# A graph-attention kernel whose input x is loaded in two halves from two queues

## The chip, the core and the metric

The kernel runs on one core of a Trainium2 chip. The metric is the device time of one execution in microseconds (us), lower is better. Times of whole executions are medians of several runs; the profile is of one execution.

## What is computed

There are 8192 nodes with 64 features in `x`, an adjacency matrix `adj` of 8192 x 8192 int32 (256 MB, nearly all zeros, with a full diagonal), a 64 x 64 matrix `W` and a vector `a` of 128 numbers. The reference, cut to what matters:

```python
h = x @ W
f1 = h @ a[:64, 0]
f2 = h @ a[64:, 0]
e = leaky_relu(f1[:, None] + f2[None, :], 0.01)
e = where(adj > 0, e, -1e12)
h_prime = softmax(e, axis=1) @ h
out = layernorm(x + elu(h_prime))      # over the 64 features
```

## The kernel before, in words

The leaky ReLU is linear on each side of zero, so the exponential of a score is a product of a factor of the row and a factor of the column on either side. The kernel therefore needs, per entry of `adj`, only the mark (edge or not) and the sign of f1 + f2. The rows are cut into S = 8 super blocks of 1024, the columns into 8 chunks of 1024. In each step d (32 of a super block, 256 columns each) TensorE turns 8 blocks of marks (L870), VectorE splits them with the signs into edges of positive and of negative score (L623, L629), and TensorE multiplies both with the weighted parts of h (L886). ScalarE makes the signs (L496). VectorE also ORs all marks into `seen` (L652), which checks at the end that the matrix holds only 0 and 1.

**Loading of adj.** GpSimd issues 68 transfers of `adj` (L366); each casts int32 to one byte on its way into `marks`, which holds one whole super block (64 KB per partition). So 10 transfers fill it at the start: 4 of 512 KB as written for the first two chunks, and 6 of 1024 KB. A transfer for a later super block is issued from inside the loop, once TensorE has turned and VectorE has looked at what lay there. GpSimd works in program order: it waits for both copies of W (the wait `pool.wait_ge(w_loaded, 32)` ahead of the first load), issues the 10 loads, waits for `q` and for VectorE's first parts, makes the weighted parts of h with `weigh` (L246, L247, L251), issues the two loads for the first chunks of the second super block, adds up h (`sum_of_h`: L408, L399, the all-reduce of L410), and then issues the next four loads.

**The start.** Three other transfers fill small tables. SyncE loads all of `x` (2048 KB, L331) with one transfer into `x_all`, whose 16 groups of 512 nodes lie side by side. ScalarE's queue loads W twice (16 KB each, L464 and L465; the second copy is for the lower half of the partitions) and `a` (L467). TensorE then works through a list in order, each item into one bank of PSUM that VectorE or ScalarE copies out in turn (even items VectorE, odd items ScalarE): `wt` (W transposed, L832), `wa` (W times a, L836), eight items `xt` (each four transposes of x, L842), sixteen items `h` (each two matmuls of x and W, L849), then two items of f1 spread over the partitions (L821). An item waits for its inputs: `wt` for both copies of W, `wa` for `a`, each `xt` for `x_loaded`. Behind the list come the maximum of f2, the exponentials `q` (ScalarE), the first parts (VectorE) and GpSimd's `weigh`.

`x_all` is read again later, where x is added to the result: on GpSimd for the super blocks 0 to 6 (L444), on VectorE for the last (L739), each behind a wait for `x_loaded`.

Of the kernel before, what the change touches and what calls it, by code (L numbers as in the profile page):

```python
# [7 lines left out]
P = 128  # L8
# [13 lines left out]
HALF = T // 2  # L22
# [10 lines left out]
def gat_layer(nc, x, adj, W, a, out):  # L33
    N, F = x.shape
    S = N // ROWS
    NB = N // P
# [17 lines left out]
    with ExitStack() as ctx:  # L54
        def sb(name, shape, dt):
            return ctx.enter_context(nc.sbuf_tensor(name, shape, dt))

        def sem(name):
            return ctx.enter_context(nc.semaphore(name))
# [34 lines left out]
        x_all = sb("x_all", [P, 2 * S, HALF, F], F32)  # L94
# [23 lines left out]
        xT = parts[:].rearrange("p t k c -> p (t k c)")[:, 0:NB * F * 2].bitcast(F32)  # L118


        x_loaded, w_loaded, a_loaded = sem("x_loaded"), sem("w_loaded"), sem("a_loaded")
        adj_loaded = [[sem(f"adj_loaded{m}{half}") for half in range(2)] for m in range(CH // 2)]
        end_loaded = [[sem(f"end_loaded{c}{half}") for half in range(2)] for c in range(4)]
        seen_made = sem("seen_made")
# [33 lines left out]
        def flat(rows):  # L158

            return rows[:].rearrange("p (g e) f -> p g (e f)", e=HALF)  # L160

        def hold(eng, signal, value):

            if isinstance(value, int):
                eng.wait_ge(signal, value)
            else:
                eng.wait_ge(signal, value).then_inc(passed[eng], 1)
# [153 lines left out]
        def where_needed(eng, general):  # L321

            eng.wait_ge(flag_ready, 1)
            with eng.If(eng.value_load(flag[0:1, 0:1], min_val=0, max_val=1) > 0):
                general()

        block = ctx.enter_context(nc.Block())

        @block.sync
        def _(sp):  # L330
            sp.dma_start(x_all[:].rearrange("p g e f -> p g (e f)"), x.rearrange("(g p e) f -> p g (e f)", p=P, e=HALF)) \  # L331
                .then_inc(x_loaded, 16)
            sp.wait_ge(last_out, 1)
            sp.dma_start(out_rows[S - 1], flat(dev)).then_inc(dev_free, 16)
            sp.wait_ge(dev_free, 16 * S)

            def general():
                rows_of = [v.rearrange("(g p e) c -> g p e c", p=P, e=HALF) for v in (adj, x, out)]
                with sp.Fori(0, NB // HALF) as g:
                    with sp.Fori(0, HALF) as e:  # L340
                        t = g * HALF + e
                        adj_rows, x_rows, out_rows = (
                            v[bass.ds(g, 1), :, bass.ds(e, 1)].rearrange("g p e c -> p (g e c)") for v in rows_of)
                        sp.dma_start(g_adj, adj_rows).then_inc(g_adj_loaded, 16)
                        sp.dma_start(g_x, x_rows).then_inc(g_x_loaded, 16)
                        hold(sp, g_out_ready, t + 1)
                        sp.dma_start(out_rows, g_dev).then_inc(g_stored, 16)

                        hold(sp, g_stored, t * 16 + 16)

            where_needed(sp, general)

        @block.gpsimd
        def _(pool):
# [50 lines left out]
            def sum_of_h():  # L405

                half = NB // 2
                link(nc.gpsimd.tensor_tensor(tree[:], h[:, 0:half], h[:, half:NB], ALU.add))  # L408
                link(fold(half, F1))
                nc.gpsimd.partition_all_reduce(hsum[:, 0], tree[:, 0], P, RADD).then_inc(hsum_ready, 1)  # L410

            def sum_of_squares():

                part = NB // 4
                pool.wait_ge(hsum_ready, 1)
                for i in range(4):
                    rows = h[:, part * i:part * i + part, 0:F]
                    into = slice(0, part) if i == 0 else slice(part, 2 * part)
                    link(nc.gpsimd.tensor_tensor(tree[:, into, 0:F], rows, rows, ALU.mult))  # L419
                    if i:  # L420
                        link(nc.gpsimd.tensor_tensor(tree[:, 0:part, 0:F], tree[:, 0:part, 0:F], tree[:, part:2 * part, 0:F],  # L421
                                                     ALU.add))
                fold(part, F).then_inc(squares_ready, 1)

            for s in range(S):
                for c in range(CH):
                    if s == 0 and c == 2:
                        sum_of_h()
                    if s == 2 and c == 7:
                        sum_of_squares()  # L430
                    if s and c == 0:
                        pool.wait_ge(high_free, s * AB + AB)
                        pool.wait_ge(low_free, s * AB + AB)
                        pool.wait_ge(ab_ready, 1)
                        pool.wait_ge(hsum_ready, 1)
                        aggregate(nc.gpsimd, link, s - 1).then_inc(agg_ready, 1)
                    if s and c == 2:
                        pool.wait_ge(recip_ready, s)
                        ratio(nc.gpsimd).then_inc(ratio_ready, 1)
                    if s and c == 4:  # L440
                        rows = block_rows(s - 1)
                        pool.wait_ge(x_loaded, 16)
                        pool.wait_ge(above_ready, s)
                        link(nc.gpsimd.tensor_tensor(rows, rows, num, ALU.add))  # L444
                        pool.wait_ge(exp_ready, s)
                        nc.gpsimd.tensor_tensor(rows, rows, below, ALU.add).then_inc(y_ready, 1)  # L446
                    if s and c == 6:
                        pool.wait_ge(seed_ready, s)
                        newton(nc.gpsimd, link, var, rstd, work)
                        normed(nc.gpsimd).then_inc(out_ready, 1)  # L450
                    if s + 1 < S and alone_at(s + 1, c) is not None:
                        load(s + 1, c, 1)
                    elif s + 1 < S and c % 2:
                        load(s + 1, c - 1, 2)
# [5 lines left out]
        def _(act):  # L460
# [4 lines left out]
            act.dma_start(w_in[F:2 * F, :], W).then_inc(w_loaded, 16)  # L465
            with nc.allow_non_contiguous_dma(reason="128 numbers"):
                act.dma_start(a_in[:, :], a.rearrange("(c f) o -> f (c o)", c=2)).then_inc(a_loaded, 16)  # L467
            act.wait_ge(consts_ready, 1)
            act.wait_ge(w_loaded, 32)
            for r in range(2):  # L470
# [85 lines left out]
        def _(dve):  # L556
# [178 lines left out]
            split()  # L735
            dve.wait_ge(above_ready, S)
            rows = block_rows(S - 1)
            dve.wait_ge(x_loaded, 16)
            link(nc.vector.tensor_tensor(rows, rows, num, ALU.add))  # L739
            dve.wait_ge(exp_ready, S)  # L740
            link(nc.vector.tensor_tensor(rows, rows, below, ALU.add))
# [75 lines left out]
        def _(pe):  # L817
# [9 lines left out]
            for n, (what, g) in enumerate(products):  # L827
                bank = acc[:, n % BANKS]
                if n >= BANKS:
                    taken(pe, n - BANKS)  # L830
                if what == "wt":
                    last = nc.tensor.transpose(bank[0:F, 0:F], w_in[0:F, :], ident[0:F, 0:F])  # L832
                elif what == "wa":
                    taken(pe, number[("wt", 0)])
                    pe.wait_ge(a_loaded, 16)
                    last = nc.tensor.matmul(bank[:, 0:2], wt2[:].rearrange("f r k -> f (r k)"), a_in[:, :],  # L836
                                            start=True, stop=True)
                elif what == "xt":
                    pe.wait_ge(x_loaded, 16)
                    for i in range(4):  # L840
                        u = 4 * g + i
                        last = nc.tensor.transpose(bank[:, P * i:P * i + P],  # L842
                                                   x_all[:, u // 2, 2 * (u % 2):2 * (u % 2) + 2].rearrange("p e f -> p (e f)"), ident[:])
                elif what == "h":
                    taken(pe, number[("xt", g // 2)])
                    taken(pe, number[("wa", 0)])
                    pe.wait_ge(w_placed, 1)
                    for i in range(2):
                        last = nc.tensor.matmul(bank[:, 2 * (F + 2) * i:2 * (F + 2) * (i + 1)], xT[:, P * (2 * g + i):P * (2 * g + i + 1)],  # L849
                                                wblk[:].rearrange("p r f -> p (r f)"), start=True, stop=True)  # L850
                else:
                    pe.wait_ge(f12c_ready, 1)
                    if g == 0:
                        pe.wait_ge(stat_ready, 1)
                        nc.tensor.transpose(f1wide[0:1, 1, 0:P], stat[:], ident[:]).then_inc(stat_turned, 1)
                    last = spread_f1(acc[:, n % BANKS], f12c[:, 4 * g:4 * g + 4, 0:1].rearrange("p t o -> p (t o)"))
                last.then_inc(product_made, 1)
# [124 lines left out]
```

## Time and profile before

| | us |
|---|---|
| median of 3 runs (lowest to highest) | 698.31 (696.58 to 698.4) |
| the profiled execution: its own time | 698.27 |
| the profiled execution: span from first to last instruction | 696.5 |
| TensorE (PE) busy in the span | 622.5 |
| mean granted TensorE clock | 0.973 |

PE is TensorE's matmuls, PEld its weight loads, DVE is VectorE, ACT is ScalarE, POOL is GpSimd, SP is SyncE. Names with a q (ACTq, POOLq) are an engine's sequencer, which issues transfers. A time in brackets behind a row of the timeline is the idle time ahead of it on its engine, and what ended that. GB/s counts what was written, so a transfer that casts int32 to one byte reads four times as much. The DMA share can go a little over 1.

### The profile page before, as it was taken

The numbers are of one execution on the slowest core, as the hardware profiler recorded it, in microseconds if no ns is written. First come the engines' busy times: TensorE is split into PE (matmuls) and PEld (weight loads), VectorE is DVE, ScalarE is ACT, GpSimd is POOL, SyncE is SP. The second block draws the span as 40 slices with busy tenths as digits, with TensorE's granted clock in tenths as the row PEclk, the third lists the DMA queues.
The fourth block names the chain that finished last, engine by engine and source line by source line (L and its number), as shares of the span: only waits on it lengthen the run. The fifth ranks groups of instructions, "written<-read, shape, count | busy, mean of one in ns | idle before, by whom it ended". The sixth has DMA issues, their size and how long they took to land.

```text
span 696.5 us, 23362 instructions
## 1 busy us (share of the span) xinstructions
PE 622.5 (89%) x10470; PEld 615.4 (88%) x10470; DVE 590.2 (85%) x977; ACT 568.6 (82%) x597; POOL 262.8 (38%) x306
## 2 busy tenths in 40 slices
PE   4788779999999998999989998999989989899960
PEld 4688779999999998999989998999989989899960
DVE  3679999889988998889968897789968888698986
ACT  2696767999969994999959995899959997699920
POOL 4199963332352239812352212512324203511200
PEclk9999999999999999999999999999999999999995
DMA  8999999999999999999999999999999999999300
GB/s 163 106 109 109 108 108 97 108 108 109 109 118 109 108 109 118 108 110 109 115 112 109 109 108 118 108 109 109 108 118 109 109 109 119 109 109 107 32 16 17
DMA packets 40550, 72.86 MB, mean 105 GB/s; under 512 B 1536, under 2 KB 9728, under 8 KB 40448
## 3 DMA queue, kind: packets, MB, share of 16 engines
q0 software_dynamic: 35904, 67.11, 96.0%
q1 hardware_dynamic: 2336, 2.36, 1.1%
q10 hardware_dynamic: 2208, 1.87, 1.0%
q8 instruction: 83, 1.36, 0.7%
q14 instruction: 19, 0.16, 0.1%
HBM read 270.57 MB, written 2.10 MB: 391 GB/s over the span
## 4 chain that ended last, share of the span: by engine, by line
PE 61%; DMA 14%; DVE 10%; issue 6%; POOL 5%; another core or an unknown queue 2%; ACT 2%; ACTq 0%; DVEq 0%; POOLq 0%
PE acc L886 48%; DMA marks<-in_adj_dram 13%; PE turned L870 12%; DVE edges L629 2%; DVE edges L623 2%; DVE seen L652 2%; POOL tree L419 1%; POOL tree L421 1%; PE acc L821 1%; ACT signs L496 1%; DMA w_in<-in_L_gnn_W_dram 1%; POOL marks L366 1%; ACT raw L462 1%; POOL tree L399 0%
## 5 line engine op out<-in xcount | busy, mean ns | idle before, releaser
L496 ACT ACTIVATE signs<-f1row,f2huge 128x1024 fp8e4<-128x1024 f32 x512 | 538.7, 1148 | 21.3 <-DVE edges L623 19.7
L886 PE MATMUL acc<-parts,edges 128*128 128x130 f16 x8192 | 513.5, 221 | 6.2 <-DVE edges L623 3.3
L886 PEld LDWEIGHTS acc<-parts,edges 128*128 128x128 fp8e5 x8192 | 481.3, 98 | 7.8 <-DVE f1row L565 4.3
L623 DVE TENSOR_TENSOR edges<-turned,signs 128x512 int32<-128x512 int32 x256 | 175.8, 687 | 68.7 <-PE turned L870 62.7
L652 DVE TENSOR_TENSOR seen<-seen,marks 128x512 int32<-128x512 int32 x256 | 215.8, 843 | 0.3
L870 PE MATMUL turned<-ident,marks 128*128 128x128 bf16 x2048 | 157.1, 220 | 33.9 <-DMA marks<-in_adj_dram 20.3
L629 DVE TENSOR_TENSOR edges<-turned,edges 128x512 int32<-128x512 int32 x256 | 174.7, 682 | 0.3
L870 PEld LDWEIGHTS turned<-ident,marks 128*128 128x128 bf16 x2048 | 125.2, 98 | 38.7 <-DVE edges L629 24.5
L366 POOL DMA_DIRECT2D marks<-in_adj_dram x68 | 52.7, 777 | 266.7 <-DVE seen L652 229.8
L462 ACT COPY raw<-acc 128x390 f32<-128x390 f32 (+1 forms) x48 | 18.3, 458 | 66.8 <-PE acc L886 65.9
L257 POOL TENSOR_TENSOR sums<-raw 128x520 f32<-128x520 f32 x7 | 8.0, 1146 | 42.0 <-issue 42.0
L246 POOL TENSOR_TENSOR sums<-h,q 128x520 f32<-128x520 f32 (+1 forms) x15 | 17.9, 1192 | 15.7 <-DVE parts L251 15.7
L302 POOL TENSOR_TENSOR tiny<-tiny 128x8 f32<-128x8 f32 x21 | 5.7, 272 | 35.6 <-DVE tiny L297 34.5
L251 POOL TENSOR_TENSOR parts<-sums,parts 128x520 f16<-128x520 f32 (+1 forms) x15 | 18.4, 1228 | 1.2
L565 DVE COPY f1row<-acc 128x512 f32<-128x512 f32 x15 | 10.4, 691 | 9.6 <-PE acc L821 9.5
L821 PE MATMUL acc<-ident,f12c 128*128 128x128 f32 x128 | 18.2, 289 | 0.0
L247 POOL TENSOR_TENSOR parts<-h,q 128x520 f16<-128x520 f32 (+1 forms) x15 | 17.9, 1194 | 0.0
L260 POOL TENSOR_TENSOR sums<-sums,ab 128x520 f32<-128x520 f32 x14 | 17.4, 1265 | 0.5
L821 PEld LDWEIGHTS acc<-ident,f12c 128*128 128x128 f32 x128 | 16.3, 199 | 0.0
L444 POOL TENSOR_TENSOR x_all<-x_all,sums 128x512 f32<-128x512 f32 x7 | 8.4, 1197 | 10.9 <-DVE sums L276 10.8
L446 POOL TENSOR_TENSOR x_all<-x_all,sums 128x512 f32<-128x512 f32 x7 | 10.7, 1526 | 2.4 <-ACT sums L512 1.9
L267 POOL TENSOR_TENSOR sums<-sums 128x520 f32<-128x520 f32 x7 | 11.1, 1589 | 0.5
(120 smaller groups left out, 209.5 us busy)
## 6 DMA issues: line engine op xcount, KB each, us to landing
marks<-in_adj_dram POOLq DMA_DIRECT2D x60, 1024.0 KB, 51.0
marks<-in_adj_dram POOLq DMA_DIRECT2D x8, 512.0 KB, 38.4
x_all<-in_x_dram SPq DMA_DIRECT2D x1, 2048.0 KB, 9.1
out_dram<-dev ACTq DMA_DIRECT2D x7, 256.0 KB, 10.7
out_dram<-dev SPq DMA_DIRECT2D x1, 256.0 KB, 2.1
w_in<-in_L_gnn_W_dram ACTq DMA_DIRECT2D x2, 16.0 KB, 5.6
a_in<-in_L_gnn_a_dram ACTq DMA_DIRECT2D x1, 0.5 KB, 6.6
```

The source lines that it names most:

```text
L246: e.tensor_tensor(wide, h[:, blocks], w, ALU.mult)
L247: link(e.tensor_tensor(high, h[:, blocks], w, ALU.mult))
L251: return e.tensor_tensor(low, wide, high, ALU.subtract)
L366: nc.gpsimd.dma_start(marks4[:, c // 2, HALF * half:HALF * half + HALF, left:left + COLS * chunks], adj_halves[s, half, :, :, COLS * c:COL ...
L462: return nc.scalar.copy(dst, src)
L496: nc.scalar.activation(signs8[:, d % 4, :, c], f1row[:, side], ACT.Relu, bias=f2huge[:, 2 * d + c:2 * d + c + 1], scale=HUGE, saturate=Fal ...
L623: nc.vector.tensor_tensor(pos32[:, d % 4], turned32[:, d % 2], signs32[:, d % 4], ALU.bitwise_and) \
L629: nc.vector.tensor_tensor(neg32[:, d % 4], turned32[:, d % 2], pos32[:, d % 4], ALU.bitwise_xor) \
L652: nc.vector.tensor_tensor(both, both, marks32[:, c // 2, 2 * i:2 * i + 2, left:left + COLS // 4], ALU.bitwise_or) \
L821: last = nc.tensor.matmul(bank[:, P * i:P * i + P], col[:, i:i + 1].to_broadcast([P, P]), ident[:], start=True, stop=True)
L870: last = nc.tensor.transpose(turned[:, d % 2, P * k:P * k + P], words[:, d // D % CH // 2, k, pairs_of(d % (2 * D))], ident16[:])
L886: last = nc.tensor.matmul(at(kind, k), made[:, d % 4, P * k:P * k + P, c], parts[:, t, kind], start=(d == 0 and c == 0 and k == k0), stop= ...
```

## The change

`x_loaded` becomes two semaphores, and the one transfer of x becomes two of 1024 KB. SyncE issues the first half (groups 0 to 7, which are the super blocks 0 to 3) where it issued the whole. ScalarE issues the second half (groups 8 to 15) right after the two copies of W and `a`, ahead of its first wait. `xt` items 0 to 3 wait for the first half, 4 to 7 for the second; GpSimd waits for the half that holds its super block, VectorE for the second.

```diff
-        x_loaded, w_loaded, a_loaded = sem("x_loaded"), sem("w_loaded"), sem("a_loaded")
+        w_loaded, a_loaded = sem("w_loaded"), sem("a_loaded")
+        x_loaded = [sem(f"x_loaded{half}") for half in range(2)]
...
+        def load_x(eng, half):
+
+            gs = slice(S * half, S * half + S)
+            eng.dma_start(x_all[:, gs].rearrange("p g e f -> p g (e f)"),
+                          x.rearrange("(g p e) f -> p g (e f)", p=P, e=HALF)[:, gs]).then_inc(x_loaded[half], 16)
...
         def _(sp):
-            sp.dma_start(x_all[:].rearrange("p g e f -> p g (e f)"), x.rearrange("(g p e) f -> p g (e f)", p=P, e=HALF)) \
-                .then_inc(x_loaded, 16)
+            load_x(sp, 0)
             sp.wait_ge(last_out, 1)
...
                     if s and c == 4:
                         rows = block_rows(s - 1)
-                        pool.wait_ge(x_loaded, 16)
+                        pool.wait_ge(x_loaded[(s - 1) // (S // 2)], 16)
...
                 act.dma_start(a_in[:, :], a.rearrange("(c f) o -> f (c o)", c=2)).then_inc(a_loaded, 16)
+            load_x(act, 1)
             act.wait_ge(consts_ready, 1)
...
-            dve.wait_ge(x_loaded, 16)
+            dve.wait_ge(x_loaded[1], 16)
...
                 elif what == "xt":
-                    pe.wait_ge(x_loaded, 16)
+                    pe.wait_ge(x_loaded[2 * g // (NB // 8)], 16)
```

## Rows read from the trace of the kernel before

**Rows 1.** The page: busy tenths of the DMA engines in 40 slices.
```profile
DMA  8999999999999999999999999999999999999300
```

**Rows 2.** Busy time by stretch (first column the stretch), last two columns DMA share and GB/s.
```profile
420.00:500.00 80.00, 75.72 (x1288) 75.23 (x1286) 67.41 (x109) 69.27 (x71) 23.59 (x30) 0.98 1.06 111
```

**Rows 3.** Chain of work that ended last: start, duration, what; from 350 us.
```profile
350.73 2.19 another core or an unknown queue
...
591.51 2.33 another core or an unknown queue
```

**Rows 4.** Waits of TensorE over the whole span: total, times, longest.
```profile
PE turned L870 <- DMA marks<-in_adj_dram: 20.3, 12, 2.8
```

**Rows 5.** Busy time by stretch around 110 us, same columns as rows 2.
```profile
104.00:107.00 3.00, 3.00 (x57) 3.00 (x55) 3.00 (x6) 3.00 (x4) 0.00 (x0) 1.00 1.06 111
...
109.00:110.00 1.00, 1.00 (x22) 1.00 (x20) 1.00 (x3) 1.00 (x2) 1.00 (x2) 1.00 0.46 45
110.00:111.00 1.00, 1.00 (x22) 1.00 (x20) 1.00 (x3) 1.00 (x2) 0.99 (x3) 1.00 0.46 18
111.00:112.00 1.00, 1.00 (x21) 1.00 (x19) 0.89 (x3) 1.00 (x2) 1.00 (x2) 1.00 0.70 49
```

**Rows 6.** Timeline of POOL, 76 to 150 us: start, busy, what, idle before.
```profile
85.67 1.70 POOL L366 DMA_DIRECT2D marks<-in_adj_dram  x2
...
108.22 1.11 POOL L410 PARTITION_ALL_REDUCE hsum<-tree  x1 [9.22 <-issue]
109.21 3.16 POOL L366 DMA_DIRECT2D marks<-in_adj_dram  x4
```

**Rows 7.** Waits of POOL between 28 and 125 us: total, times, longest.
```profile
POOL sums L246 <- DVE parts L251: 15.7, 2, 14.8
```

**Rows 8.** Timeline of the first 60 us, all engines, in part.
```profile
0.74 0.44 SPq L331 DMA_DIRECT2D x_all<-in_x_dram  x1
...
2.01 0.74 ACTq L467 DMA_DIRECT2D a_in<-in_L_gnn_a_dram  x1
...
8.13 7.70 POOL L366 DMA_DIRECT2D marks<-in_adj_dram  x10 [7.04 <-DMA w_in<-in_L_gnn_W_dram]
...
8.76 0.56 PE L836 MATMUL acc<-a_in,wt 64*128 64x2 f32 x2 [0.52 <-DVE wt L565]
...
9.90 5.71 PE L842 MATMUL acc<-ident,x_all 128*128 128x128 f32 x32 [0.58 <-DMA x_all<-in_x_dram]
...
13.61 0.59 ACT L462 COPY parts<-acc 128x512 f32<-128x512 f32 x1 [1.12 <-PE acc L842]
...
30.59 0.84 POOL L246 TENSOR_TENSOR sums<-h,q 128x390 f32<-128x390 f32 x1 [14.76 <-DVE parts L251]
```

**Rows 9.** Chain of work, first 60 us: the second copy of W.
```profile
1.36 6.46 DMA w_in<-in_L_gnn_W_dram
```

**Rows 10.** DMA issues: count, KB each, median us from issue to landing.
```profile
x_all<-in_x_dram SPq DMA_DIRECT2D x1, 2048.0 KB, 9.1
out_dram<-dev ACTq DMA_DIRECT2D x7, 256.0 KB, 10.7
out_dram<-dev SPq DMA_DIRECT2D x1, 256.0 KB, 2.1
w_in<-in_L_gnn_W_dram ACTq DMA_DIRECT2D x2, 16.0 KB, 5.6
a_in<-in_L_gnn_a_dram ACTq DMA_DIRECT2D x1, 0.5 KB, 6.6
```

**Rows 11.** Busy time by stretch, first 12 us, same columns as rows 2.
```profile
2.00:4.00 2.00, 0.00 (x0) 0.00 (x0) 1.77 (x9) 0.00 (x0) 0.00 (x0) 1.00 0.93 266
4.00:6.00 2.00, 0.00 (x0) 0.00 (x0) 0.07 (x1) 0.00 (x0) 0.00 (x0) 1.00 1.05 351
...
9.00:10.00 1.00, 0.42 (x3) 0.33 (x4) 0.00 (x0) 0.94 (x5) 0.99 (x3) 1.00 0.15 12
10.00:11.00 1.00, 1.00 (x5) 1.00 (x6) 0.00 (x0) 0.03 (x1) 1.00 (x2) 1.00 0.59 38
```

## The prediction, made before the changed kernel was run

> **What bounds the kernel now.** I read the page first. The DMA engines stand at 9 tenths in every slice but the first and the last three [rows 1], and a stretch of 80 us in the middle has a DMA share of 1.06 [rows 2]. TensorE is nearly as busy, so the next question is which of the two waits. In the chain of waits, TensorE stops for 2 to 3 us about every 80 us, four times from 350.73 to 591.51 us, for something that the chain calls an unknown queue [rows 3]; the waits of TensorE name it: 20.3 us in 12 waits for `adj` [rows 4]. So the stream of `adj` sets the pace, and whatever moves that stream moves the end, us for us.
>
> Where does this stream have slack? I went through it in stretches. It has one hole: around 110 us the share falls to 0.46, 0.46 and 0.70, and 45, 18 and 49 GB/s are written where 111 are usual [rows 5]. Against 111 that is 66 + 93 + 62 = 221 KB too little, **about 2.0 us of stream lost**. The timeline of POOL says why: it issues two loads at 85.67, then sums h, and issues the next four only at 109.21, behind a gap of 9.22 us ahead of its all-reduce [rows 6]. By then the loads already issued have run out. What sets 109.21? From its first `weigh` at 30.59 [rows 8] on, POOL waits for another engine once more, for 15.7 - 14.8 = 0.9 us [rows 7]; all else is its own work in program order. And 30.59 is when the start of the kernel delivers `q` and the first parts. So, read backwards: end of the kernel, adj stream, hole at 110 us, POOL's four loads, POOL's chain, the start. An earlier start of the stream by itself only makes the hole longer; **an earlier end of the preamble shortens it**, up to those 2.0 us and what the stream gains itself.
>
> What sets the preamble? In the first 60 us, the second copy of W is issued at 1.36 and lands 6.46 later [rows 9], at 7.82. That releases TensorE's `wt` and POOL's first load at 8.13 [rows 8]. `wa` runs from 8.76 to 9.32 [rows 8]; `xt` starts at 9.90, after 0.58 us of waiting for x [rows 8], which lands at 0.74 + 9.1 = 9.84 [rows 8, 10]. From there the items follow each other. 16 KB of W need 6.46 us, where 256 KB stored at the end, on idle DMA engines, need 2.1 [rows 10]: W travels beside the 2 MB of x.
>
> **The change, part by part.**
>
> First half on SyncE's queue. The issue stays one instruction of 0.44 us [rows 8] on an engine that then waits for the end. Its data: by 4 us 2 x 266 = 532 KB are through, then 351 GB/s [rows 11], so 1049 KB are through at 4 + 517/351 = 5.5 us, where the whole x holds the engines to about 8.8 (532 + 351 x 4.8 = 2217 KB). With the tail of about 1 us between last data and landing (8.8 to 9.84) the first half lands near 6.5. `xt` then no longer waits for it: the 0.58 goes, less about 0.08 of hand-over, **-0.5 us**.
>
> W and `a`. From 5.5 us on they have the engines to themselves. The trace has no transfer behind a half x, so I bound the landing of the second copy. No sooner than the first copy lands today: the median of the two is 5.6 [rows 10] and the second needs 6.46 [rows 9], so the first needs 2 x 5.6 - 6.46 = 4.7 from an issue near 0.75, and lands near 5.5. No later than 7.82, as now. Inside that, a clean transfer of 2.1 [rows 10] begun at 5.5 would end at 7.6, but its issue and descriptors lie behind it by then; about two thirds of it left ends at 7.0. I take 7.0, a little nearer to the late end, since the order on its own queue stays: **-0.8 us** (0 to -2.3). TensorE's `wt` and `wa` move with it, as `a` comes on the same queue (now 2.01 + 6.6 = 8.6 [rows 8, 10], needed at 8.76) and speeds up likewise. So `xt` starts at 9.90 - 0.5 - 0.8 = 8.6.
>
> Second half on ScalarE's queue. One issue of some 0.5 us behind the one of `a`, which ends at 2.75 [rows 8]: 3.3, far ahead of ScalarE's first work, which waits for W. It costs nothing there; without that cover it would cost its 0.5. The data starts behind `a`: not before 5.5, nor after `a` has landed, near 7.8; I take 6.5. At 351 GB/s [rows 11] 1049 KB need 3.0 us: through at 9.5, landed at 10.5. It is needed by the fifth `xt`. Now ScalarE starts to copy the fourth at 13.61, having waited for TensorE [rows 8], so the fifth starts at about 13.5, 3.6 after the first; in the changed kernel at 12.2. **Margin 1.7 us**, cost 0.
>
> The adj stream. POOL's first load follows W. Now it is issued at 8.13 and the stream comes up with 12 and 38 GB/s in 9 to 11 us [rows 8, 11]. It moves by -0.8 as well, and the second half of x lies beside its slow first microsecond. If it takes some of the stream's time there, the stream loses at most what it moves (0.8 x 351 = 280 KB, under 1 us). The hole at 110 us covers that; without the hole it would be paid in full.
>
> Waits of later stages (POOL at the fourth chunk of each super block, DVE at the end) fall on transfers landed hundreds of us before: 0.
>
> **Sum.** Preamble -0.5 - 0.8 = -1.3 us, POOL's loads at 107.9 in place of 109.21, hole shorter by 1.3 less the 0.8 that the stream runs ahead, end -1.3. The profiled execution took 698.27 (span 696.5 and 1.8 around it), 0.04 under the median shown: **697.0 us**.
>
> **The rivals.**
>
> No gain. W may be slow for reasons other than x: then its landing stays, only the 0.58 can go, or POOL's gap of 9.22 us [rows 6], whose cause the trace does not show, hangs on the stream and not on POOL's chain. For it: the first copy of W, beside the same x, needed 4.8 and the second 6.46 [rows 9, 10], so place in the queue counts too. Against it: 2.1 on idle engines. Time 697.8 to 698.3. The Trainium skill has a rule that points this way (DMA: Bandwidth & Descriptors, "Issuing engines are not separate DMA queues"): transfers from all engines run on the same 16 DMA engines and interleave, and a second issuing engine saves only issue time. By that rule the split of x saves nothing in transfer, 698.3; the trace agrees that they share (W beside x), and my gain rests on order alone.
>
> Slower: **the second half meets the adj stream.** Place: the fifth `xt` on TensorE, behind which h, `q` and POOL's chain stand. Price: a 256 KB store beside the stream needs 10.7 us against 2.1 [rows 10], 256 / 8.6 = 30 GB/s. If the second half starts only at 8.0, after `a` has landed, about 0.7 MB is through when the stream is up at 10; the other 0.35 MB at 30 to 60 GB/s takes 6 to 12 us and lands at 17 to 23. It decides from 13.5 on, where the fifth `xt` stands today. Then 3.5 to 9.5 us come on top: 702 to 708, nearest 703. For it: each transfer of ScalarE's queue has been slow so far. Against it: they were slow beside x, and x has left by then.
>
> Faster: the second copy of W lands where the first does today, at 5.5. Then `xt` starts at 9.90 - 2.3 - 0.5 = 7.1, needs the second half at 10.7, and the start is 2.8 us earlier: 695.5. For it: the half x ends at 5.5. Against it: the second copy comes out behind the first on its queue.
>
> **How the numbers follow.** No change that a measurement can tell is 0.3%, 2.1 us: 696.2 to 700.4. Chances: forecast (696.3 to 697.7) 0.55, no gain 0.15, slower 0.15, faster 0.15. Faster by over 0.3%: the last case and a little of the first, 0.18; slower: the collision but for its mildest end, 0.14; the rest 0.68. Range: from the faster case, 695.4, to the mild end of a collision, 700.2; most of the collision (0.12) and the edge below stay outside.
>
> **What would show it.** Right: W landed near 7.0, `xt` at 8.6 with no second wait for x inside it, POOL's first `weigh` near 29.3, its four loads near 107.9, the hole still there, and TensorE's 80 us waits each 1.3 us earlier. Wrong: W at 7.8; or a stall between the fourth and fifth `xt`; or POOL's loads earlier and the waits of TensorE not, which would mean that the hole is not where the end is set.

## The result, and the profile after

The changed kernel takes **696.54 us** in the median of 20 runs (695.04 to 698.12), the kernel before 698.32 (696.58 to 701.51): a ratio of 0.9976, 95% interval 0.9967 to 0.9986, which is 1.0 to 2.3 us less. The profiled execution took 697.1 (span 695.3) against 698.27 (696.5). The same two kernels beside each other on a chip twice more gave 0.9972 (0.9961 to 0.9983) and 0.9983 (0.9969 to 0.9996).

The start, in the timeline and the chain of the changed kernel (answers to [rows 8, 9]):

```profile
1.36 5.31 DMA w_in<-in_L_gnn_W_dram
```

```profile
2.69 0.61 ACTq L331 DMA_DIRECT2D x_all<-in_x_dram  x1
...
6.98 7.68 POOL L372 DMA_DIRECT2D marks<-in_adj_dram  x10 [5.89 <-DMA w_in<-in_L_gnn_W_dram]
...
8.05 6.19 PE L849 MATMUL acc<-ident,x_all 128*128 128x128 f32 x32
...
11.76 0.59 ACT L468 COPY parts<-acc 128x512 f32<-128x512 f32 x1 [1.12 <-PE acc L849]
...
29.21 0.84 POOL L247 TENSOR_TENSOR sums<-h,q 128x390 f32<-128x390 f32 x1 [14.55 <-DVE parts L252]
```

W lands at 1.36 + 5.31 = 6.67 in place of 7.82, POOL's first load moves from 8.13 to 6.98, `xt` from 9.90 to 8.05, without the bracket that said 0.58 us of waiting for x. The 32 transposes run in one piece: the second half was there for the fifth item. They took longer, though, 6.19 us against 5.71 in [rows 8], so that of the 1.85 us at the first `xt` 1.38 reach POOL's first `weigh` (29.21 against 30.59). The DMA issues confirm it (answers to [rows 10]; count, KB each, us from issue to landing):

```profile
x_all<-in_x_dram SPq DMA_DIRECT2D x1, 1024.0 KB, 5.7
x_all<-in_x_dram ACTq DMA_DIRECT2D x1, 1024.0 KB, 7.6
...
w_in<-in_L_gnn_W_dram ACTq DMA_DIRECT2D x2, 16.0 KB, 4.9
a_in<-in_L_gnn_a_dram ACTq DMA_DIRECT2D x1, 0.5 KB, 4.9
```

The halves land at 0.74 + 5.7 = 6.4 and 2.69 + 7.6 = 10.3. POOL's timeline further on, and the stretch from 104 to 114 us, first of the changed kernel, then of the kernel before (columns as in [rows 2]; answers to [rows 5, 6]):

```profile
84.23 1.70 POOL L372 DMA_DIRECT2D marks<-in_adj_dram  x2
...
105.38 0.77 POOL L416 PARTITION_ALL_REDUCE hsum<-tree  x1 [7.83 <-DVE seen L659]
106.03 3.16 POOL L372 DMA_DIRECT2D marks<-in_adj_dram  x4
```

```profile
104.00:114.00 10.00, 10.00 (x180) 10.00 (x178) 9.44 (x16) 10.00 (x11) 3.79 (x5) 1.00 1.01 94
```

```profile
104.00:114.00 10.00, 10.00 (x181) 10.00 (x179) 9.63 (x16) 10.00 (x11) 4.14 (x5) 1.00 0.89 85
```

The two early loads are 85.67 - 84.23 = 1.44 us sooner, the four late ones 109.21 - 106.03 = 3.2 us. In these 10 us the stream misses 17 in place of 26 GB/s of its 111: 170 KB in place of 260 KB, a hole of 1.5 in place of 2.3 us. The four loads gain more than the hole does. When they are issued at 106.03, the stream still has work: it goes on until 108 us and only then falls.

```profile
107.00:108.00 1.00, 1.00 (x21) 1.00 (x19) 0.96 (x3) 1.00 (x2) 1.00 (x2) 1.00 1.22 104
108.00:109.00 1.00, 1.00 (x22) 1.00 (x20) 1.00 (x2) 1.00 (x2) 1.00 (x2) 1.00 0.70 61
```

TensorE's waits for `adj` cost as much as before (20.5 us in 11 waits, against 20.3 in 12), and in the chain they end earlier (answers to [rows 3]; first the changed kernel, then the two waits of the kernel before that [rows 3] leaves out):

```profile
349.93 2.11 another core or an unknown queue
430.05 2.49 another core or an unknown queue
...
510.42 2.41 another core or an unknown queue
...
590.80 2.90 another core or an unknown queue
```

```profile
430.82 2.71 another core or an unknown queue
...
511.47 2.15 another core or an unknown queue
```

349.93 + 2.11 = 352.04 stands against 352.92 in [rows 3], and the next three ends are 1.0, 0.8 and 0.1 us earlier: 0.9, 1.0, 0.8, 0.1, and none of them 1.3.

### The profile page after: what moved, and what is told of

The parts are those of the page before. It is cut to its first block, busy times and chain, and to the rows that moved or that the text cites. A ratio compares the mean times of both kernels' runs of the same rounds, so it can differ in the third digit from the quotient of the medians.

```text
span 695.3 us, 23363 instructions
## 1 busy us (share of the span) xinstructions
PE 623.2 (90%) x10470; PEld 616.0 (89%) x10470; DVE 590.1 (85%) x977; ACT 569.0 (82%) x597; POOL 263.8 (38%) x306
## 3 DMA queue, kind: packets, MB, share of 16 engines
q8 instruction: 83, 1.36, 0.7%
## 4 chain that ended last, share of the span: by engine, by line
PE 76%; DVE 8%; DMA 6%; issue 4%; another core or an unknown queue 2%; ACT 1%; POOL 1%; ACTq 0%; DVEq 0%
PE acc L893 59%; PE turned L877 15%; DMA marks<-in_adj_dram 6%; DVE edges L636 2%; DVE edges L630 2%; PE acc L828 2%; DVE seen L659 2%; ACT signs L503 1%; DMA w_in<-in_L_gnn_W_dram 1%; POOL marks L372 1%; DVE f1row L572 1%; ACT raw L468 0%; DVE sums L261 0%; DVE tiny L286 0%
## 5 line engine op out<-in xcount | busy, mean ns | idle before, releaser
L630 DVE TENSOR_TENSOR edges<-turned,signs 128x512 int32<-128x512 int32 x256 | 175.9, 687 | 70.0 <-PE turned L877 63.7
L877 PE MATMUL turned<-ident,marks 128*128 128x128 bf16 x2048 | 157.4, 220 | 33.9 <-DMA marks<-in_adj_dram 20.5
## 6 DMA issues: line engine op xcount, KB each, us to landing
out_dram<-dev ACTq DMA_DIRECT2D x7, 256.0 KB, 10.5
```

The lines of the kernel that those rows point to most:

```text
L630: nc.vector.tensor_tensor(pos32[:, d % 4], turned32[:, d % 2], signs32[:, d % 4], ALU.bitwise_and) \
L877: last = nc.tensor.transpose(turned[:, d % 2, P * k:P * k + P], words[:, d // D % CH // 2, k, pairs_of(d % (2 * D))], ident16[:])
```

## The experiments

Theory A is that of the prediction: the end hangs on the adj stream, the stream on POOL's loads near 109 us, these on the preamble. Ratios are to runs of the kernel before on the same chip; each kernel had 4 to 12 runs. The experiments ran on three chips. A hole of the stream is given by what is written from 104 to 114 us, against 111 GB/s without one.

**Both halves on SyncE's queue.** Does halving x help W, or the place of the second half?

```diff
             load_x(sp, 0)
+            load_x(sp, 1)
...
-            load_x(act, 1)
```

> Both halves of x go out on SyncE's queue, one behind the other; W and a stay alone on ScalarE's. Theory A (the gain comes from W, which no longer travels beside the second half, because that stands behind W on W's own queue): here the second half follows the first at once, so W is beside x as before and lands near 7.8; only the wait for x (0.58 us) goes, xt starts near 9.35, GpSimd's first weigh near 30.1, and the time is 0.5 us under before, 697.8. Rival B (halving x alone helps W, as the first transfer is shorter): W lands near 6.7 as in the changed kernel, xt near 8.05, and the time is that of the changed kernel, 696.5.

```profile
7.68 7.70 POOL L373 DMA_DIRECT2D marks<-in_adj_dram  x10 [6.58 <-DMA w_in<-in_L_gnn_W_dram]
...
8.94 0.55 PE L843 MATMUL acc<-a_in,wt 64*128 64x2 f32 x2 [1.15 <-DMA a_in<-in_L_gnn_a_dram]
...
9.42 6.07 PE L849 MATMUL acc<-ident,x_all 128*128 128x128 f32 x32
...
30.47 0.84 POOL L247 TENSOR_TENSOR sums<-h,q 128x390 f32<-128x390 f32 x1 [15.09 <-DVE parts L252]
```

In its timeline, W releases POOL at 7.68 us. A later kernel with x in one transfer (below, the kernel before with the sum later) also had its first load at 7.68, and the kernel before has 8.13; the kernels with the second half behind W have 6.75 to 6.98. So halving alone does nothing for W that the scatter would not, and rival B is out. Here `wa` waits for `a`, and `xt` starts at 9.42, 0.5 sooner than before, as theory A said. Further on theory A missed: the transposes took 6.07 us, and the first `weigh` came at 30.47, 0.1 sooner than before, where 0.5 was expected. Time 696.91, ratio 0.9988 (0.9972 to 1.0003): under before by about what A said (0.5 us), but the interval takes in both no gain and the changed kernel's 0.9976, so the time decides nothing. What the timeline decides is where W's gain comes from.

**Each xt waits for both halves.** The stream starts early, the preamble late.

```diff
-                    pe.wait_ge(x_loaded[2 * g // (NB // 8)], 16)
+                    for half in range(2):
+                        pe.wait_ge(x_loaded[half], 16)
```

> The changed kernel with the same transfers, but each xt item waits for both halves. The adj stream starts as in the changed kernel (W near 6.7, first load near 7.0), xt only when the second half has landed, near 10.3 in place of 8.05. Theory A (the end hangs on the preamble by way of GpSimd's chain and its four loads near 106 to 109 us): first weigh near 31.5, the four loads 2.2 us later than in the changed kernel, the hole in the stream back at about 2 to 3 us, and the time 2.2 over the changed kernel: 698.7, no better than before. Rival B (an earlier start of the adj stream is what gives the gain): the stream starts as early as in the changed kernel, so 696.5.

```profile
6.82 7.68 POOL L372 DMA_DIRECT2D marks<-in_adj_dram  x10 [5.73 <-DMA w_in<-in_L_gnn_W_dram]
...
9.87 5.49 PE L850 MATMUL acc<-ident,x_all 128*128 128x128 f32 x32 [1.91 <-DMA x_all<-in_x_dram]
...
30.33 0.84 POOL L247 TENSOR_TENSOR sums<-h,q 128x390 f32<-128x390 f32 x1 [15.83 <-DVE parts L252]
...
109.55 3.16 POOL L372 DMA_DIRECT2D marks<-in_adj_dram  x4
```

```profile
104.00:114.00 10.00, 10.00 (x181) 10.00 (x178) 9.01 (x16) 9.67 (x10) 3.89 (x5) 1.00 0.75 71
```

Time **698.99**, ratio 1.0011 (0.9995 to 1.0027). The stream starts as early as in the changed kernel (6.82), and nothing is left of the gain. The four loads are back at 109.55, and the hole is larger than before, 71 GB/s: an early start of the stream has only emptied the queue sooner. Rival B is out; this is the run that carries theory A. The cleanest reading is against the kernel before: the first `weigh` (30.33 against 30.59) and the four loads (109.55 against 109.21) are where they were, only the stream starts 1.3 us earlier, and the time is no better. The expected steps did not all come. The first `weigh` was 1.1 us later than in the changed kernel and not 2.2, as the transposes ran faster (5.49 against 6.19), and the four loads were 3.5 us later and not 2.2, of which 2.0 are the gap ahead of the all-reduce (9.82 against 7.83). So the time met theory A's 698.7 with a smaller delay of the preamble and a longer gap.

**The second half issued late**, into the adj stream: the mechanism of the slower rival.

```diff
-            load_x(act, 1)
             act.wait_ge(consts_ready, 1)
             act.wait_ge(w_loaded, 32)
+            load_x(act, 1)
```

> The changed kernel, but ScalarE issues the second half of x only when W has landed, so that it meets the adj stream; all else as in the changed kernel. It tests the price of the slower rival. Issue near 7.3, first data near 8.4, about 0.3 to 0.5 MB through when the stream is up at 10. Theory A: the rest goes at 30 to 70 GB/s beside the stream, lands between 18 and 32 us, the fifth xt waits for it (at 11.5 in the changed kernel), GpSimd's chain is late by as much, and the time is 6 to 20 us over the changed kernel: 703 to 716. Rival B (the rings share fairly by bytes, so the rest comes within 3 to 4 us): landed by 14, 1 to 3 us over the changed kernel, 697.5 to 699.5.

```profile
6.63 0.41 ACTq L331 DMA_DIRECT2D x_all<-in_x_dram  x1
...
6.86 7.70 POOL L372 DMA_DIRECT2D marks<-in_adj_dram  x10 [5.76 <-DMA w_in<-in_L_gnn_W_dram]
...
12.35 3.65 PE L849 MATMUL acc<-ident,x_all 128*128 128x128 f32 x16 [0.75 <-DMA x_all<-in_x_dram]
```

```profile
9.00:10.00 1.00, 1.00 (x7) 1.00 (x6) 0.69 (x1) 0.28 (x3) 1.00 (x2) 1.00 1.05 373
10.00:11.00 1.00, 1.00 (x7) 1.00 (x6) 0.22 (x1) 0.51 (x1) 1.00 (x3) 1.00 1.10 388
```

My price was wrong. The second half landed 5.6 us after its issue, and the fifth `xt` started at 12.35, with 0.75 us of waiting. From 9 to 11 us 373 and 388 GB/s are written, where the stream alone writes some 111: the half of x, issued 0.2 us ahead of POOL's first load, went through first, and the stream came up behind it. Time 697.46, ratio 0.9992 (0.9977 to 1.0007), at the low edge of rival B (697.5 to 699.5).

**All of x behind W and a**, on ScalarE's queue, nothing on SyncE's: the collision at its largest.

```diff
-            sp.dma_start(x_all[:].rearrange("p g e f -> p g (e f)"), x.rearrange("(g p e) f -> p g (e f)", p=P, e=HALF)) \
-                .then_inc(x_loaded, 16)
...
                 act.dma_start(a_in[:, :], a.rearrange("(c f) o -> f (c o)", c=2)).then_inc(a_loaded, 16)
+            act.dma_start(x_all[:].rearrange("p g e f -> p g (e f)"), x.rearrange("(g p e) f -> p g (e f)", p=P, e=HALF)) \
+                .then_inc(x_loaded, 16)
```

> All of x in one transfer of ScalarE's queue behind W and a; nothing on SyncE's. W travels alone. Theory C (what is on the rings first goes first, as the late second half showed): W lands near 4, the first adj load is issued near 4.2, x starts near 4 and lands near 11, the stream comes up only near 10, xt starts near 11, 1.1 us later than in before; time 0.5 to 1.5 over before, 1.001 to 1.002. Theory D (rings share by turns, as the stores beside the stream at 10.7 us for 256 KB suggest): the stream starts near 6.3, 1.2 MB of x are left beside it and need 20 us or more, xt cannot start before 25, and the time is 10 to 20 us over before. Theory E (W's landing, so the stream's start, is the gain): 2 to 4 us under before.

```profile
3.67 7.68 POOL L364 DMA_DIRECT2D marks<-in_adj_dram  x10 [2.58 <-DMA w_in<-in_L_gnn_W_dram]
...
17.19 5.40 PE L842 MATMUL acc<-ident,x_all 128*128 128x128 f32 x32 [12.11 <-DMA x_all<-in_x_dram]
...
116.99 3.16 POOL L364 DMA_DIRECT2D marks<-in_adj_dram  x4
```

```profile
x_all<-in_x_dram ACTq DMA_DIRECT2D x1, 2048.0 KB, 14.5
...
w_in<-in_L_gnn_W_dram ACTq DMA_DIRECT2D x2, 16.0 KB, 2.0
```

Time **706.64**, ratio 1.0132 (1.0111 to 1.0152). None of the three expectations had its number. W alone needs 2.0 us in the median, which shows what x beside it costs. x itself needed 14.5 us beside the stream in place of 9.1, so this time the rings did share, less harshly than theory D said. What matters for theory A is the rest: the four loads move from 109.21 to 116.99, **+7.8**, and the span from 696.5 to 704.3, **+7.8**, although POOL's first load went out 4.5 us earlier than before. The stream ran dry twice here: nothing at all was written from 90 to 94 and from 116 to 118 us, each time ahead of late loads of POOL (two at 92.92, four at 116.99).

**POOL's sum of h behind the next pair of loads.** If the hole costs time, this takes away what is left of it.

```diff
-                    if s == 0 and c == 2:
+                    if s == 0 and c == 4:
                         sum_of_h()
```

> The changed kernel, with GpSimd's sum of h moved behind the next pair of adj loads (chunk 4 in place of 2 of the first super block), so that four loads and not two are on the queue before its all-reduce. Theory A (what is left of the hole near 110 us, about 1.3 us of stream, comes from those late loads, and the stream sets the end): that pair is issued near 87 us, the stream writes 111 GB/s from 104 to 114 us, the time is 1.3 us under the changed kernel: 695.2. Rival B (the hole is made up for later, or its loss is not on the path to the end): the stream is whole at 110 us and the time stays at 696.5.

```profile
84.62 3.16 POOL L372 DMA_DIRECT2D marks<-in_adj_dram  x4
```

```profile
104.00:114.00 10.00, 10.00 (x181) 10.00 (x179) 9.14 (x15) 9.67 (x10) 2.45 (x3) 1.00 1.06 109
```

Four loads are now issued at 84.62, and the hole is gone (109 GB/s). Time 695.32, ratio 0.9964 (0.9951 to 0.9978). Beside the unaltered kernel on one chip:

> The changed kernel unaltered, on one chip with the next, for a direct comparison. Every theory: 696.0 to 696.6, 0.997 to 0.998 of before.

> The changed kernel with the sum of h behind the next pair of adj loads, as before, on one chip with the unaltered one. Theory A (what is left of the hole at 110 us is on the path): 0.5 to 1.3 us under the unaltered changed kernel, 0.996 of before. Rival B (it is not): the same as the unaltered one.

696.61, ratio 0.9983 (0.9969 to 0.9996), without the move, and **695.2**, ratio 0.9959 (0.9945 to 0.9972), with it: 1.4 us between the medians, a little over the 0.5 to 1.3 that theory A gave. With the runs of the other two chips the medians are 696.61 of 23 repeated runs of the unaltered kernel and 695.28 of 21 with the move. What was left of the hole, 1.5, 1.3 and 0.6 us in the three profiles of the unaltered kernel (94, 97 and 104 GB/s), was on the path. This is the fastest version of the study.

**The same move with the late xt**, and **with x in one transfer**.

> The changed kernel with the sum of h moved behind the next pair of loads, and each xt waiting for both halves of x. With loads enough ahead of the sum there should be no hole, so the preamble should have about 2 us of slack. Theory A: xt starts 2 us later (9.9 in place of 7.8), GpSimd's first weigh near 31, the stream whole at 110 us, and the time that of the changed kernel with the move alone, 0.996 to 0.997 of before; without the move the same later xt cost 2.5 us. Rival B (a later preamble costs its time by another way, by VectorE's or TensorE's own chain): 2 us more than the move alone, 0.999 of before.

> The kernel before, with GpSimd's sum of h moved behind the next pair of adj loads; x in one transfer as before. Theory A (hole at 110 us, and only through it the preamble): the hole is gone, 110 GB/s from 104 to 114 us, then the start of the stream (9.9 against 8.7 to 8.9 in the changed kernel) sets the end: 2.0 us under before less nothing, some 1.0 to 1.2 over the changed kernel with the same move (which gave 0.9964 of before): 0.998 of before, about the time of the changed kernel without the move. Rival B (the gain of the changed kernel does not run over the hole): the move gives as much here as there, 1.2 us, and the gap between the two kernels stays 1.7 us.

> The changed kernel, unaltered, beside the others of this group on one chip. Every theory: 0.997 to 0.999 of before; GpSimd's first weigh near 29.2, its four loads within 106 to 108, a hole of 1 to 2 us left near 110 us.

```profile
9.80 5.47 PE L850 MATMUL acc<-ident,x_all 128*128 128x128 f32 x32 [1.78 <-DMA x_all<-in_x_dram]
...
30.24 0.84 POOL L247 TENSOR_TENSOR sums<-h,q 128x390 f32<-128x390 f32 x1 [15.68 <-DVE parts L252]
```

```profile
104.00:114.00 10.00, 10.00 (x181) 10.00 (x178) 9.38 (x16) 9.34 (x10) 2.34 (x3) 1.00 1.06 109
```

With both, the late `xt` (9.80) made the first `weigh` 1.1 us later than with the move alone (30.24 against 29.11) and cost little: 695.84, ratio 0.9975 (0.9961 to 0.999). That is 0.5 us over the move alone by the medians and 0.8 by the ratios (0.9964), on another chip; without the move the same wait had cost 698.99 - 696.42 = 2.6 us (the second is the unaltered kernel of this group, the first ran on another chip). The time alone is weak, as these are six runs, 0.9975 lies outside theory A's 0.996 to 0.997, and the interval just takes in rival B's 0.999. In the traces the stream writes 109 GB/s from 104 to 114 us in both, and the spans agree (693.0 and 693.1): without a hole this much of the preamble is slack, which is theory A read from the other side.

The kernel before with the move took 696.39, ratio 0.9987 (0.9973 to 1.0), close to the 0.998 of theory A; but 0.9987 against 0.9964 is also the gap of 1.6 us that rival B named, and the intervals overlap, so the time decides nothing between them. The unaltered kernel of this group took 696.42, ratio 0.9972; its loads came at 106.02, at the early edge of what was expected, and the hole left was 0.6 us (104 GB/s) and not 1 to 2.

**The stream in all profiles.** The GB/s of stretches of 1 us, added up from the start, show to about 0.2 us how far the stream is ahead (each entry is rounded by itself). 12 MB are written a little ahead of the place of the hole, 20 MB well behind it. Where nothing holds the stream back in between, the 8 MB take 73.5 to 73.8 us.

| kernel | 12 MB by | 20 MB by | between | span |
|---|---|---|---|---|
| before | 102.2 | 177.9 | 75.7 | 696.5 |
| before, sum later | 101.5 | 175.2 | 73.6 | 693.7 |
| changed | 100.9 | 175.9 | 75.1 | 695.3 |
| changed, first repeat (106.02) | 100.9 | 175.0 | 74.1 | 697.2 |
| changed, second repeat | 100.7 | 175.6 | 74.9 | 694.1 |
| both halves on SyncE | 101.6 | 177.5 | 75.9 | 696.2 |
| each xt waits for both | 100.9 | 178.2 | 77.3 | 696.6 |
| second half late | 102.8 | 176.9 | 74.1 | 698.4 |
| all of x behind W | 107.5 | 185.8 | 78.3 | 704.3 |
| changed, sum later (two profiles) | 100.7, 100.9 | 174.3, 174.5 | 73.6, 73.5 | 693.2, 693.1 |
| changed, sum later, late xt | 100.6 | 174.4 | 73.8 | 693.0 |

In nine of these twelve profiles the time from 20 MB to the end is 518.4 to 518.9 us. So where the stream stands behind the hole sets the span, as theory A says. The other three lose 0.8 to 3.6 us on the way to the end (changed, its first repeat, second half late). The table also speaks on the kernel before with the move: it is 0.6 to 0.8 us behind the changed kernel with the move at 12 MB and still only 0.7 to 0.8 at 20 MB, so that without a hole the earlier start of the stream is what is left of the change. That is theory A and not rival B, on one profile of it.

## Why the prediction was right, and where not

**The path** (stream, hole, POOL's loads, preamble) held. Start of the stream alone: no gain (698.99). Preamble 7.3 us later than before (`xt` 17.19 against 9.90): end 7.8 later. Hole closed: 1.4 less, and a late `xt` then costs 0.5 to 0.8 in place of 2.6.

**The sum.** The -1.3 was a stream 0.8 us ahead and a hole shorter by 0.5. By the table both terms were too small: 1.3 us ahead at 12 MB and a hole shorter by 0.7, 2.0 in all. The median gained 1.8 (1.0 to 2.3). The profiled pair gained 1.2, close to the forecast by luck, as 0.8 of the 2.0 were lost again towards the end.

**The start.** Forecast and measured: W 7.0 and 6.67, `xt` 8.6 and 8.05, first half landed 6.5 and 6.4, second 10.5 and 10.3, first `weigh` 29.3 and 29.21. The -0.8 for W was -1.15. That `weigh` came where it was forecast is luck: `xt` gained 1.85 in place of 1.3, and the slower transposes took 0.5 back. The prediction let the items follow each other as before. They do not: TensorE did 5 to 7 of them per us until 13 us and 11 or 12 from there on, before until 14 us, so an earlier start has more of them at the slow rate. The granted clock reads 1.00 in all these stretches, so it does not tell why. The only other profile with x in one transfer from SyncE (the kernel before with the sum later) has its first load at 7.68, `xt` at 9.29 and `weigh` at 29.77, where the changed kernel and its versions with the same start have `weigh` at 28.88 to 29.38: the gain at `weigh` is 0.4 to 1.7 us, depending on the pair. The wait for x went, and no wait came in its place between the fourth and fifth `xt`; ScalarE copies the fourth at 11.76, so the fifth started near 11.7, 1.4 us after the half had landed.

**POOL's four loads** were forecast 1.3 us earlier and came 3.2 earlier. The step that failed is that I took the gap ahead of the all-reduce as constant, and the end as moving with these loads us for us. It was 9.22 before and 7.83 after, with 1.11 and 0.77 for the all-reduce itself, and across the other kernels it lies between 7.68 and 10.01, also with x in one transfer (8.24); in the three profiles of the changed kernel alone it is 7.83, 8.09 and 8.88. So most of this surplus is likely scatter of that gap and no part of the change, but one profile of the kernel before cannot show it, and what ends the gap is not settled. Of the 3.2 us the stream got 2.0, since it still had work when the loads came. Nor does their time alone set the hole: issued at 106.03 and 106.02, they left 94 and 104 GB/s.

**TensorE's waits** were forecast 1.3 us earlier each, and moved by 0.9, 1.0, 0.8 and 0.1 us in this pair of profiles: the right way, and by less than the 2.0 us that the stream was ahead. Where the rest went between the stream and TensorE is open.

**The rivals.** No gain: refuted by W at 6.67 and by the ratio. The gain came from order: W travelled beside one half of x in place of the whole, with the other half behind it on its own queue. The Trainium skill (DMA: Bandwidth & Descriptors, "Issuing engines are not separate DMA queues") has it that transfers of all engines share the same DMA engines and that a second issuing engine saves only issue time. For x itself the trace agrees: its 2 MB are landed at 10.3 us, no earlier than before (9.84). Slower: the mechanism exists (706.64 with all of x behind W), but its price for half an x was far off. I took the 30 GB/s of a store issued into a running stream; a load that went out just ahead of the stream was through at 373 GB/s in its stretch and pushed the stream back instead, by 1.9 us at 12 MB. Faster: the second copy of W landed at 6.67 and not at 5.5, and the median stayed above its 695.5.

## What to carry to other kernels

A stream that looks busy all the time can still have one hole, and the hole decides which part of the start counts: here an earlier start of the stream was worth nothing as long as the preamble stayed late, since the hole grew by as much. With the preamble earlier too, both counted, and filling the hole at its source (four loads issued ahead of a long sum, not two) was worth nearly as much again. Once the hole was gone, it was the other way round: this much of the preamble was slack. Put a small transfer on which everything waits ahead of the large one, and split the large one only as far as the first consumer needs it. Check what each half then meets: the same x behind W as one piece cost 8.7 us.

## What was not expected of the hardware

Single runs of one kernel scatter by 3 us, and a profile shows one reason. In the run of the unaltered changed kernel with 697.2 us of span, though its four loads came at 106.02, TensorE waited for `adj` late, and the next 32 matmuls took 3.13 us where 1.81 are usual (chain of work, and the stretch):

```profile
628.46 1.81 PE acc L893 x32
630.27 2.58 another core or an unknown queue
632.85 0.14 issue
632.99 0.61 PE turned L877 x8
633.59 3.13 PE acc L893 x32
```

```profile
633.00:637.00 4.00, 4.00 (x45) 4.00 (x46) 1.89 (x3) 4.00 (x5) 0.00 (x0) 0.60 1.12 106
```

The granted clock of that stretch is 0.60, so most of it ran at 1.2 in place of 2.4 GHz, right behind an idle time of 2.7 us. Earlier in the kernel such a loss does no harm: in the kernel before, the granted clock was 0.72 and 0.62 from 433 to 438 us, behind a wait of 2.7 us, and the next two of the long waits for `adj` still ended 80.1 and 80.2 us apart, as against 80.6 for the one ahead. In the run shown here, 40 us before TensorE's last matmul, no such wait was left to make it up in. In the kernel before, the wait at that place was 0.56 us and the clock stayed at 1.00 from 634 us on. The clock explains at most some 1.6 us (1.3 of these 32 matmuls, 0.3 of the 8 turned blocks that follow, 0.76 against 0.45 us). Why `adj` came late there, and whether this accounts for all of the scatter, is open.
